# Four early weight chunks of a graph layer go to other buffers, and the gathers are issued in another order

**Profile.** The page is one execution under the profiler, slowest core; times in us unless marked ns, Lnnn a source line. Parts: engine busy times, 40 slices in busy tenths (PEclk is TensorE's granted clock), DMA queues, the critical chain, the costliest instruction groups (busy, mean ns, idle before and its releaser), DMA issues.

```text
span 336.4 us, 4141 instructions
## 1 busy us (share of the span) xinstructions
PE 307.6 (91%) x1358; PEld 196.4 (58%) x1363; DVE 254.6 (76%) x433; ACT 176.7 (53%) x437; POOL 160.1 (48%) x148
## 2 busy tenths in 40 slices
PE   0899799999999999999999999879997968989995
PEld 0687488855666666656666665555753635533533
DVE  4655526557999999997698888599997869996253
ACT  3873333272467762779356666366454637752102
POOL 3010047406777777778767877567776300000000
PEclk9999899999999999999999999969999997999997
DMA  7999969997999999999999999999999999999103
GB/s 253 344 358 414 395 247 325 373 403 284 364 390 413 410 408 411 407 408 412 416 409 411 408 408 414 415 408 410 411 408 411 407 409 400 348 414 408 55 0 125
DMA packets 34425, 122.06 MB, mean 363 GB/s; under 512 B 4058, under 2 KB 4570, under 8 KB 34404
## 3 DMA queue, kind: packets, MB, share of 16 engines
q0 software_dynamic: 19008, 69.21, 52.2%
q1 hardware_dynamic: 14004, 47.34, 36.7%
q10 hardware_dynamic: 1392, 5.24, 3.8%
HBM read 115.49 MB, written 6.29 MB: 362 GB/s over the span
## 4 chain that ended last, share of the span: by engine, by line
DMA 32%; POOL 26%; PE 16%; DVE 11%; issue 9%; ACT 5%; ACTq 0%; SPq 0%; DVEq 0%
DMA Gq<-q_ho,ids 23%; POOL Gq L382 14%; POOL Gp L368 13%; PE psG L849 7%; DMA W<-weights 4%; DMA q_ho<-T 3%; DVE Gp L667 3%; DVE Gp L671 2%; PE psG L1062 2%; DVE Wl L620 1%; DMA xs<-x 1%; ACT Wh L412 1%; PE psG L1057 1%; PE psG L1013 1%; PE psW L1051 1%
## 5 line engine op out<-in xcount | busy, mean ns | idle before, releaser
L667 DVE TENSOR_TENSOR Gp<-Gp,Gq 128x1024 f32<-128x1024 f32 x65 | 79.4, 1221 | 26.5 <-DMA Gq<-q_ho,ids 23.8
L368 POOL DMA_INDIRECT Gp<-p_ho,ids x60 | 75.5, 1258 | 46.2 <-DMA p_ho<-T 26.9
L382 POOL DMA_INDIRECT Gq<-q_ho,ids x60 | 68.2, 1136 | 43.8 <-issue 15.2
L991 PE MATMUL psG<-W,hT 128*128 128x512 f32 x192 | 86.2, 600 | 0.0
L671 DVE SCALAR_TENSOR_TENSOR Gp<-Gp,wa 128x1024 f32<-128x1024 f32 x65 | 79.1, 1216 | 0.3
L477 ACT ACTIVATE RW<-ohs,ewh 128x256 fp32r<-128x256 f32 x66 | 33.3, 504 | 58.4 <-DVE ohs L658 54.1
L991 PEld LDWEIGHTS psG<-W,hT 128*128 128x128 f32 x192 | 35.9, 193 | 39.9 <-issue 39.4
L899 PE MATMUL psW<-RW,ohd 128*128 128x256 f32 x264 | 44.6, 291 | 0.3
L899 PE MATMUL psA<-RL,ohd 128*128 128x256 f32 x240 | 37.2, 303 | 4.8 <-ACT RL L487 4.4
L899 PEld LDWEIGHTS psW<-RW,ohd 128*128 128x128 f32 x264 | 36.3, 189 | 3.8 <-issue 2.9
L899 PEld LDWEIGHTS psA<-RL,ohd 128*128 128x128 f32 x240 | 32.3, 201 | 9.4 <-ACT RL L487 8.1
(11 more groups left out here) (173 smaller groups left out, 354.8 us busy)
## 6 DMA issues: line engine op xcount, KB each, us to landing
W<-weights SPq DMA_DIRECT2D x63, 512.0 KB, 7.6
Gp<-weights SPq DMA_DIRECT2D x8, 512.0 KB, 10.3
Gq<-weights SPq DMA_DIRECT2D x4, 512.0 KB, 11.9
pre_f<-weights SPq DMA_DIRECT2D x3, 512.0 KB, 9.2
xs<-x SPq DMA_DIRECT2D x2, 512.0 KB, 3.9
h_rows<-h ACTq DMA_DIRECT2D x1, 1024.0 KB, 6.2
pre_l<-weights SPq DMA_DIRECT2D x2, 512.0 KB, 7.4
p_ho<-T ACTq DMA_DIRECT2D x2, 512.0 KB, 6.0
```

The costliest lines, as they stand in the source:

```text
L368: nc.gpsimd.indirect_dma_start(out=Gp[:, i % NP, :], out_offset=None, in_=p_oo if t <= OO_TILES else p_ho, in_offset=bass.IndirectOffsetOn ...
L382: nc.gpsimd.indirect_dma_start(out=Gq[:, i % NQ, :], out_offset=None, in_=q_oo if t <= OO_TILES else q_ho, in_offset=bass.IndirectOffsetOn ...
L667: nc.vector.tensor_tensor(Gp[:, i % NP, :], Gp[:, i % NP, :], Gq[:, i % NQ, :], ALU.add).then_inc(s_sum, 1)
L991: last = nc.tensor.matmul(psG[:, 2 * t + half, :], hT[:, k, t * P:(t + 1) * P], W[:, s, half * HALF:(half + 1) * HALF], start=u != 1 and k ...
```

**Old kernel.**

- median of 3 runs: 337.41 us (336.85 to 340.8)
- profiled execution: 338.22 us, span 336.4 us
- busy: TensorE / VectorE / ScalarE / GpSimd: 307.6 / 254.6 / 176.7 / 160.1 us
- bytes moved, mean rate: 122.06 MB, 363 GB/s
- rate in slices 1 to 12 of 40 (8.4 us each): 253 344 358 414 395 247 325 373 403 284 364 390 GB/s
- rate in slices 13 to 33 (101 to 277 us): 404 to 416 GB/s
- VectorE idle before L667, released by a gather into `Gq`: 23.8 us of 26.5 us

**Task.**

```python
h = relu(layernorm(x))
# layer 0
feat = concatenate([h[src], h[dst]], axis=1)          # 8448 x 2048
e_hh = relu(feat[:128] @ W_hh + b_hh)                 # first 128 edges
e_oo = relu(feat[128:768] @ W_oo + b_oo)
e_ho = relu(feat[768:] @ W_ho + b_ho)                 # the other 7680
logit = concatenate([e_hh, e_oo, e_ho]) @ W_a + b_a
alpha = softmax of logit over the edges with one dst
z = segment_sum(alpha * h[src], dst)
x = x + concatenate([relu([h, z][:64] @ W_hn + b_hn), relu([h, z][64:] @ W_on + b_on)])
# layer 1
h = relu(layernorm(x))
x = x + h @ scatter(edge_weight at (src, dst)).T + bias
```

**Change tried.** The four early chunks of unit three that have places among the row buffers are now chunks 9 to 12 and not 5 to 8, and lie in `Gp[6:10]` and not in `Gq[4:8]`. Their loads are issued in the head, behind the first four chunks and the small inputs and ahead of chunk 4 of the ring; before, they were issued one by one between the ring's loads of unit three. Chunks 5 to 8 come through the ring. The eight first gathers by destination wait for no chunk any more; they are issued after six gathers by source, and the seventh to tenth by source, behind them, each wait until TensorE has used the chunk in their place.

```diff
 PRE_HEAD = 5
-PRE = PRE_HEAD + 4
+PRE_MID = list(range(PRE_HEAD + WSLOTS, PRE_HEAD + WSLOTS + 4))
+PRE = PRE_HEAD + len(PRE_MID)
+MID_SLOT = 6
...
+def order_of(q):
+
+    if q < SPLIT:
+        return q
+    return q + PRE_HEAD if q < SPLIT + WSLOTS else q + PRE
+
+
 def uses_before(q):
 
     gone = q - WSLOTS
-    if gone < SPLIT:
-        return gone + 1
-    return gone + PRE + 1 if gone < TOPS else TOPS + PRE + (gone - TOPS) // 2 + 1
+    return order_of(gone) + 1 if gone < TOPS else TOPS + PRE + (gone - TOPS) // 2 + 1
...
-        pre = [pre_f[:, n, :] for n in (1, 2, 0)] + [pre_l[:, n, :] for n in range(2)]
-        pre += [Gq[:, WSLOTS + n, :] for n in range(PRE - PRE_HEAD)]
+        pre = dict(enumerate([pre_f[:, n, :] for n in (1, 2, 0)] + [pre_l[:, n, :] for n in range(2)]))
+        pre.update((n, Gp[:, MID_SLOT + i, :]) for i, n in enumerate(PRE_MID))
...
             def load(q):
-                row = (q if q < SPLIT else q + PRE) * P
+                row = order_of(q) * P
                 sp.dma_start(W[:, q % WSLOTS, :], weights[row:row + P, :]).then_inc(s_w[q % WSLOTS], 16)
...
+            def load_early(n):
+                sp.dma_start(pre[n], weights[(SPLIT + n) * P:(SPLIT + n + 1) * P, :]).then_inc(s_pre[n], 16)
+
+            for n in PRE_MID:
+                load_early(n)
             for q in range(WSLOTS, TOPS + 2 * LATE_TOP):
...
                 load(q)
-                if WSLOTS < q < SPLIT and q % 2 and q // 2 - 2 < PRE_HEAD or SPLIT <= q < SPLIT + PRE - PRE_HEAD:
-                    n = q // 2 - 2 if q < SPLIT else PRE_HEAD + q - SPLIT
-                    if q >= SPLIT:
-                        sp.wait_ge(s_wused, q - WSLOTS + 1)
-                    sp.dma_start(pre[n], weights[(SPLIT + n) * P:(SPLIT + n + 1) * P, :]).then_inc(s_pre[n], 16)
+                if WSLOTS < q < SPLIT and q % 2 and q // 2 - 2 < PRE_HEAD:
+                    load_early(q // 2 - 2)
...
             def p_rows(i):
...
+                elif 0 <= i - MID_SLOT < len(PRE_MID):
+                    pool.wait_ge(s_wused, SPLIT + PRE_MID[i - MID_SLOT] + 1)
                 elif i == NP - 2:
                     pool.wait_ge(s_hsT, 4)
...
             def q_rows(i):
...
-                elif i >= WSLOTS:
-                    pool.wait_ge(s_wused, SPLIT + PRE_HEAD + i - WSLOTS + 1)
...
-            for i in range(NP):
+            for i in range(MID_SLOT):
                 p_rows(i)
             for i in range(NQ):
                 q_rows(i)
+            for i in range(MID_SLOT, NP):
+                p_rows(i)
             for i in range(NQ, len(GATHERED)):
                 q_rows(i)
                 if i - NQ + NP < len(GATHERED):
                     p_rows(i - NQ + NP)
...
                     n = c * KC + k
-                    q = SPLIT + n - PRE
-                    if n < PRE:
+                    if n in pre:
                         pe.wait_ge(s_pre[n], 16)
+                        rows = pre[n]
                     else:
+                        q = SPLIT + n - (PRE_HEAD if n < PRE_MID[0] else PRE)
                         chunk_in(q)
-                    rows = pre[n] if n < PRE else W[:, q % WSLOTS, :]
+                        rows = W[:, q % WSLOTS, :]
```

More of the change, by code:

```diff
@@ L211, in gnn_block @@
         s_w = [sem(f"w_in{i}") for i in range(WSLOTS)]
-        s_pre = [sem(f"early_w_in{n}") for n in range(PRE)]
+        s_pre = {n: sem(f"early_w_in{n}") for n in pre}
         s_hi, s_lo, s_wused = sem("w_high_made"), sem("w_low_made"), sem("w_used")
```

**Predicted.** The prediction took the head as bound by weight loads and about 93 to 277 us by transfers. Late gathers of 5.7 MB less 2.1 MB gave 9 us; it took 8 us as likeliest: 345.5 us, range 338 to 351.

**Effect.** The edit cost 4.1% of the run time.

| | before | after |
|---|---|---|
| median, 10 runs each | 336.71 us | 350.08 us |
| ratio, 95% interval | | 1.0406 (1.0382 to 1.043) |
| span of the profiled execution | 336.4 us | 348.1 us |
| mean granted clock of TensorE | 0.975 | 0.946 |

What follows compares the result with a forecast made beforehand.

Steps and rivals of the forecast that it cites:

- the mechanism: On GpSimd, issuing in order: gathers held for chunks 9 to 12 delay later gathers, and the lost transfers cost time.
- its own sum: Whole kernel: 5.7 MB of late gathers, 2.1 MB of it bandwidth moved loads no longer want; 3.6 MB is 9 us.
- a transfer not made early is paid for at the end: From about 93 to 277 us transfers bound the kernel at 404 to 416 GB/s; 3.6 MB lost is 9 us.
- chunks 11 and 12 come at 99 to 102 us and the ninth gather near 105 us: Third unit and GpSimd: the ninth gather by destination, before at 89.44 us, comes five and a half pairs late, 5.7 MB.
- the 2.1 MB of the moved loads: In the later transfers: bandwidth that the loads moved to the head no longer want, some 2.1 MB of the 5.7 MB.
- The head's term: In the head: four loads of 0.52 MB, 5.1 us, gaps taking 2 us; second unit estimated to end 2.5 us later.
- the first sum stays near 82.6 us: On VectorE: counts, following the later TensorE, hold the first sum near 82.6 us despite earlier rows by destination.
- The gain that was granted: After the head: store of q_ho 5 us for 11.35, first rows by destination about 73 us for 77.83; buys little.

**Why the prediction was right, and where its sizes were off.**

The prediction was 345.5 us, range 338 to 351, slower by over 2% as the likeliest; measured were 350.08 us, against 336.71 us before. The direction and the mechanism held; the loss was forecast at 8 us, one below the 9 us that its own sum gave, and is 13.4 us, near the upper end of the range.

**The main cause** of the slower time is the order of the gathers on GpSimd. It issues in order, and the seventh to tenth gather by source now wait until chunks 9 to 12 of the third unit (the product with `W_hh`) are used, with every later gather behind them. GpSimd stood still for 16.3 us in four waits, and the ninth gather by destination went out at 108.50 us and not at 89.44 us. With these waits and this order alone added to the kernel before, the ratio was 1.0267 (1.0174 to 1.0361), 346.23 us against 337.09 us. With the changed kernel's loads and places kept and only the held gathers issued behind free ones, it fell from 1.0406 to 1.0167 (1.0127 to 1.0207), 342.76 us.

**The step that a transfer not made early is paid for at the end** held. The forecast was 3.6 MB of lost transfers, 9 us; by 140 us the changed kernel had moved 45.78 MB for 50.97 MB, and 5.19 MB at the 410 GB/s of the saturated middle are 12.7 us. The spans differ by 11.7 us. The three other kernels keep to it: 3.77, 1.76 and 3.86 MB behind, worth 9.2, 4.3 and 9.4 us, with spans 8.0, 3.2 and 7.5 us longer. The Trainium skill, page "DMA: Bandwidth & Descriptors", section "Issuing engines are not separate DMA queues", says that transfers started by the scalar, sync or gpsimd engine all run on the same 16 DMA engines and interleave. The trace agrees: row gathers of GpSimd and weight loads of SyncE together stay at 404 to 416 GB/s from slice 14 to slice 34 of the changed kernel (113 to 296 us).

**The step that chunks 11 and 12 come at 99 to 102 us and the ninth gather near 105 us** was right in order and 3.5 us short. Chunk 12 ended at 103.2 us; behind it three more gathers by source had to be issued, from 103.46 to 108.2 us, before the one that VectorE wanted. This is the term that was mis-sized most. The ninth gather went out 19.1 us late and not 15.6 us; at the forecast's own pace, a pair of gathers (1.05 MB) in 2.84 us, that is an estimated 7.0 MB and not 5.7 MB. Less the 2.1 MB of the moved loads it is 4.9 MB, or 12 us at 410 GB/s, close to the 11.7 us by which the spans differ.

**VectorE's wait for that gather was not in the forecast.** Issued at 108.50 us, it let the ninth sum start only at 117.01 us, after a wait of 9.61 us; with the waits and the order alone the same wait was 10.05 us. It is the same loss seen from VectorE and hardly a further one: the transfers ran at 346 and 396 GB/s in the windows from 108 to 116 us, some 0.3 MB under the full rate.

**The head's term was mis-sized**: the second unit was to end 2.5 us later and ended 4.4 us later (last copy at 69.51 us, 65.14 before). The forecast's own figures, 5.1 us of loads less 2 us of gaps, leave 3.1 us, and the chunk that the head waits for landed 37.86 - 34.88 = 3.0 us late. The rest is TensorE's clock. Its matmuls paused from 35.8 to 39.6 us, until ScalarE, behind the cast of that chunk, had copied the first unit's sums out; the granted clock was 0.50 in both windows from 40 to 48 us (0.60 and 1.00 before), and the first twelve matmuls of the unit took 5.42 us for 4.53 us, the two bias matmuls ahead of them 1.22 us for 0.73 us. The Trainium skill, page "TensorE: Matmul & The Clock Gate", section "What's actually happening", gives the engine two levels, 1.2 and 2.4 GHz, and the lower one after idling. The trace agrees: 0.50 is the lower level, and here it follows the pause. That the loads made this slow stretch longer is not shown. With the four loads put back no pause there was longer than 0.82 us, and the twelve matmuls took 5.42 us all the same; with the loads in the head and the held gathers issued last the pause was 3.1 us, and they took 4.24 us.

**The step that the first sum stays near 82.6 us** missed by 2.2 us (84.81 us): VectorE's counts follow TensorE, whose second unit ended 4.4 us later and not 2.5 us.

**The gain that was granted** came, and bought nothing, as forecast: the two parts of the store of `q_ho` took 2.8 us in the median for 10.3 us, and the first gather by destination came at 73.77 us (73 forecast, 77.83 before). VectorE was not ready for it.

**The price of the head** is the smaller part by these runs. With only the four loads put back to the third unit the ratio was 1.0221 (1.017 to 1.0272), 345.07 us, so most of the loss stayed; with the loads in the head and the held gathers issued last 5.7 us were left, the price of that order in it. The intervals of the two ratios overlap; clearer are the bytes missing by 140 us, 3.86 MB and 1.76 MB of the 5.19 MB. The loads in the head without any gather held were not tried.

**What to carry to other kernels.**

Where one engine issues all gathers in order, a wait put on one gather is a wait on every later one: ask not when its own consumer needs it, but what stands behind it in the queue. In a stretch bound by transfers, count the bytes moved by a fixed time in both traces; the deficit over the saturated rate gave each loss here to about 2 us, always on the high side. Before moving a transfer earlier, look at what will queue behind it: here four loads made the chunk that the head waits for 3.0 us late.

**What the runs showed that was not expected.**

A chunk that landed 3.0 us late went with an end of the second unit 4.4 us late, as twelve matmuls ran longer at a clock of 0.50; but with the loads put back they took the same 5.42 us, so the length of that slow stretch is not a plain effect of the loads. And putting the free gathers first brought the transfers back to 409 GB/s in 92 to 116 us, yet VectorE waited 12.2 us in four waits for the gathers put last; the end moved by less than these waits, 5.7 us over the kernel before with the price of the loads in it.
